# Paged attention in a four-layer block: cached values loaded page by page through SyncE's queue

## The edit

SyncE loads the values page by page too. `CacheLoads.load` reads the 16 page numbers into registers once, issues the 16 key pages, waits for the mixing of the buffer's last batch, and issues 16 value pages of 32 rows x 4 KB each. The queries (a_qk) and new values (a_vn) follow after that. GpSimd's gathers and their row numbers go, with the four small loads and two VectorE operations that made the row numbers in the setup.

```diff
-    def load_keys(self, sp, b, s, slot_free=None):
+    def load(self, sp, b, s, keys_free=None, values_free=None):
...
         for j in range(NPP):
             sp.dma_start(self.keys[s][:, j].rearrange("p h k -> p (h k)"),
                          self.d["kT_pages"][bass.ds(pages[j], 1)].rearrange("o p f -> (o p) f")).then_inc(self.k_in[s], 16)
-    def load_values(self, s, j):
-
-        self.nc.gpsimd.indirect_dma_start(self.values[s][:, j, :], None, self.d["v_rows"],
-                                          bass.IndirectOffsetOnAxis(ap=self.rows[s][:, j:j + 1], axis=0)).then_inc(self.v_in[s], 16)
+        if values_free:
+            values_free()
+        for j in range(NPP):
+            rows = slice(j % (P // PSIZE) * PSIZE, (j % (P // PSIZE) + 1) * PSIZE)
+            sp.dma_start(self.values[s][rows, j // (P // PSIZE), :],
+                         self.d["v_pages"][bass.ds(pages[j], 1)].rearrange("o k f -> (o k) f")).then_inc(self.v_in[s], 16)
...
-                        cache.load_keys(sp, b, s, None if early(b, 2) else lambda: sp.wait_ge(scored, (b - 1) * HK))
+                        if early(b, 2):
+                            cache.load(sp, b, s)
+                        else:
+                            cache.load(sp, b, s, lambda: sp.wait_ge(scored, (b - 1) * HK), lambda: sp.wait_ge(mixed, (b - 1) * HK))
                     sp.dma_start(qk[s][:], g["qk_scr"][at(b)].rearrange("o p g r -> (o p) g r")).then_inc(qk_in[s], 16)
-                    if not early(b, 2):
-                        sp.wait_ge(mixed, (b - 1) * HK)
                     sp.dma_start(vn[s][:], g["v_scr"][bass.ds(b * S, S), :]).then_inc(vn_in[s], 16)
...
-                    if 3 <= h < 3 + VCH and not early(n, HK) and not (isinstance(n, int) and n >= NU - HK):
-                        cache.load_values(1 - s, h - 3)
```

More of the change, by code:

```diff
@@ L198, in _ @@
                 sp.dma_start(g["bt"][:], d["itok_Bx16_0_63"].rearrange("b (o n) -> o (b n)", o=1)).then_inc(in_m, 16)
-                for q in range(NPP // VCH):
-                    sp.dma_start(g["vpage"][q * PSIZE:(q + 1) * PSIZE, :], d["vpages"][q:q + 1, :].to_broadcast([PSIZE, B * VCH])).then_inc(in_m, 16)
                 sp.dma_start(g["vec"][:, 0:d["vectors"].shape[1]], d["vectors"]).then_inc(in_m, 16)
@@ L210, in _ @@
                 sp.wait_ge(res_in, 16)
-                sp.wait_ge(in_m, 16 * 16)
+                sp.wait_ge(in_m, 16 * 12)
             @block.gpsimd
@@ L338, in rotary_angles @@
         tsc(g["bmask"][:, m, :], g["lens"][:, 3, :], g["cols"][:, 5 + m:6 + m], 0.5, ALU.is_equal, ALU.mult)
-    chain(nc.vector.tensor_copy(g["vpf"][:], g["vpage"][:]))
-    tsc(g["vrow"][:], g["vpf"][:], float(PSIZE), g["cols"][:, 7:8], ALU.mult, ALU.add)
     chain(nc.vector.tensor_copy(g["posf"][:], g["posi"][:]))
@@ L863, in _ @@
                 load(1, 1)
-                cache.load_keys(sp, 0, 0)
+                cache.load(sp, 0, 0)
                 def step(grp, slot, tile, n, table):
@@ L906, in _ @@
                     low_part(0, 0, k)
-                cache.take_rows(pool, 0, 0)
-                for j in range(VCH):
-                    cache.load_values(0, j)
                 rotary_steps(pool, step)
@@ L1061, in __init__ @@
         self.values = [c.sb("a_vb0", [P, VCH, HK * D])]
-        self.rows = [c.sb(f"a_vidx{n}", [P, VCH], I32) for n in range(2)]
         self.k_in, self.v_in = ([c.sem(f"att_{x}{n}") for n in range(2)] for x in ("k_in", "v_in"))
-        self.rows_taken, self.gate = c.sem("att_rows_taken"), c.sem("att_gate_pool")
+        self.gate = c.sem("att_gate_pool")
     def second_slot(self, c):
@@ L1074, in load_keys @@
             skip_runtime_bounds_check_because="the block table names pages of the cache")[1]
-        if slot_free:
-            slot_free()
+        if keys_free:
+            keys_free()
         for j in range(NPP):
@@ L1187, in step @@
                 def step(n, u, i, more):
[L1188 to L1196, removed]
+                    v = u % 2
                     pool.wait_ge(inverse, n + 1)
@@ L1203, in step @@
                         low_keys(*ahead(n, u, i, 2))
-                    if 3 <= h < 3 + VCH and not early(n, HK) and not (isinstance(n, int) and n >= NU - HK):
-                        cache.load_values(1 - s, h - 3)
                 for n in range(2):
                     low_keys(n, n, 0)
-                cache.take_rows(pool, 1, 1)
-                for j in range(VCH):
-                    cache.load_values(1, j)
                 unit_steps(pool, step)
@@ L1368, in mix @@
                     if h == 0:
-                        pe.wait_ge(v_in[s], (i + 1) * (16 * VCH))
+                        pe.wait_ge(v_in[s], (i + 1) * (16 * NPP))
                         pe.wait_ge(vn_in[s], (i + 1) * 16)
@@ L1940, in program @@
             "lens": c.sb("lens", [P, 4, B]), "vec": c.sb("vectors", [P, 2 * IT + 4 * KT]), "rows": c.sb("w3_rows", [P, IT, 3]),
-            "bt": c.sb("bt_sb", [1, B * NPP], I32), "vrow": c.sb("vrow", [P, B * VCH], I32), "lmask": c.sb("lmask", [P, KT, B]), "amask": c.sb("amask", [P, B]),
+            "bt": c.sb("bt_sb", [1, B * NPP], I32), "lmask": c.sb("lmask", [P, KT, B]), "amask": c.sb("amask", [P, B]),
             "bmask": c.sb("bmask", [P, 2, B]),
@@ L1963, in program @@
         for name, shape, dt in (("ints", [P, 4, B], I32), ("posi", [P, TT], I32), ("spos", [P, TT], F32), ("posf", [P, TT], F32),
-                                ("invf", [P, D // 2], F32), ("nw", [P, 2, D], F32), ("vpage", [P, B * VCH], I32), ("vpf", [P, B * VCH], F32),
-                                ("fr", [P, 2, TT, D // 2], F32), ("fk", [P, 2, TT, D // 2], F32)):
+                                ("invf", [P, D // 2], F32), ("nw", [P, 2, D], F32), ("fr", [P, 2, TT, D // 2], F32), ("fk", [P, 2, TT, D // 2], F32)):
             g[name] = cf_.sb("b_" + name, shape, dt)
@@ L2084, in layouts @@
     a["kT_pages"] = i["L1_cond_k_cache"].transpose(0, 3, 2, 1).reshape(PAGES, P, HK * PSIZE)
-    a["v_rows"] = i["L1_cond_v_cache"].reshape(PAGES * PSIZE, HK * D)
-    a["vpages"] = i["itok_Bx16_0_63"].reshape(B, VCH, NPP // VCH).transpose(2, 0, 1).reshape(NPP // VCH, B * VCH)
+    a["v_pages"] = i["L1_cond_v_cache"].reshape(PAGES, PSIZE, HK * D)
     a["w1_o"] = i["L1_cond_Wo"].T.reshape(HQ, P, H)
```

## The computation

```
kc = k_cache[block_table].reshape(bsz, 512, 8, 128)      # block_table: 32 x 16 page numbers, data
vc = v_cache[block_table].reshape(bsz, 512, 8, 128)
k_all, v_all = concat([kc, k]), concat([vc, v])          # 544 keys per sequence
scores = q @ k_all.T * SCALE, masked by cache_seqlens, softmax over 544 keys
o = probs @ v_all                                        # 32 query heads, 4 to one key/value head
```

## Baseline

| | |
|---|---|
| measured time, median of 3 | 1972.92 us (1969.94 to 1973.67) |
| the profiled execution: span | 1968.5 us |
| TensorE matmul busy | 1714.6 us (87%) |
| VectorE, ScalarE, GpSimd busy | 1306.8, 809.0, 822.9 us |
| two batches of attention, 1145 to 1189 us: TensorE busy | 43.92 of 44.00 us, granted clock 1.00 |
| same stretch: VectorE, ScalarE, GpSimd busy | 35.61, 31.84, 28.05 us |
| same stretch: DMA engines' busy share | 0.76 at 246 GB/s |
| GpSimd's gathers (L1089) over the kernel | 147.9 us in 128 |
| SyncE waiting at L1078 (keys) for the scores | 266.6 us in 30 waits |

### Profiler output for the unedited kernel

How to read it: one execution, slowest core, us unless ns; L and a number is a source line. 1 busy time by engine, 2 the same in 40 slices (tenths; PEclk the granted TensorE clock), 3 DMA queues, 4 the chain that set the end, 5 groups by cost and what they waited for, 6 DMA issues and landing times. The chain is left out here.

```text
span 1968.5 us, 35047 instructions
## 1 busy us (share of the span) xinstructions
PE 1714.6 (87%) x9858; PEld 1426.3 (72%) x9858; DVE 1306.8 (66%) x3397; ACT 809.0 (41%) x1772; POOL 822.9 (42%) x936
## 2 busy tenths in 40 slices
PE   0699886888888979999999999999889994759988
PEld 0688774666666769899999999988768872547777
DVE  7244445999999168777887788778535542654573
ACT  1111113333333257777777777777501111532110
POOL 1012125555555146666666666666432213551000
PEclk9899998999999989999999999999989997879999
DMA  2511245232323267777778877787354426950112
GB/s 102 194 54 53 73 152 172 88 104 85 107 86 107 102 196 244 250 256 253 238 240 252 257 247 238 250 255 242 102 153 144 133 88 252 349 171 19 56 51 91
DMA packets 217598, 319.98 MB, mean 163 GB/s; under 512 B 20195, under 2 KB 160131, under 8 KB 215236
## 3 DMA queue, kind: packets, MB, share of 16 engines
q1 hardware_dynamic: 196628, 244.02, 37.9%
q0 software_dynamic: 20912, 75.25, 11.8%
HBM read 265.11 MB, written 54.08 MB: 162 GB/s over the span
## 5 line engine op out<-in xcount | busy, mean ns | idle before, releaser
L1201 POOL TENSOR_SCALAR a_pn<-a_pr,a_rc 128x544 f32<-128x544 f32 x256 | 183.8, 718 | 249.2 <-DVE a_rc L1324 249.1
L1376 PE MATMUL a_oo<-a_ptm,a_vb 128*128 128x128 f32 x2048 | 269.8, 275 | 0.9 <-ACT a_ob L1227 0.9
L1376 PEld LDWEIGHTS a_oo<-a_ptm,a_vb 128*128 128x128 f32 x2048 | 253.1, 191 | 1.3 <-issue 1.2
L1246 ACT ACTIVATE a_pr<-a_sm,a_mx 128x544 f32<-128x544 f32 x256 | 189.7, 741 | 11.4 <-DVE a_mx L1313 10.7
L1313 DVE CUSTOM_DVE_ANT_0 a_sm<-a_sc,a_mask 128x544 f32<-128x544 f32 x256 | 182.5, 713 | 14.5 <-issue 9.5
L900 POOL TENSOR_TENSOR q_qc<-q_qn,rope 128x512 f32<-128x512 f32 x80 | 121.9, 1524 | 153.0 <-DVE q_qn L1003 153.0
L114 PE MATMUL a_sc<-a_kh,a_qh 128*128 128x256 f32 (+1 forms) x512 | 170.5, 333 | 14.1 <-DVE a_kl L1283 13.0
L1283 DVE TENSOR_TENSOR a_kl<-a_kb,a_kh 128x384 fp32r<-128x384 f32 x256 | 172.6, 674 | 0.0
L1362 PE MATMUL a_tpm<-ident_sb,a_pn 128*128 128x128 f32 x1024 | 168.9, 288 | 2.8 <-POOL a_pn L1201 2.8
L114 PE MATMUL q_acc<-q_wh,xh 128*128 128x512 f32 x384 | 159.5, 415 | 9.3 <-POOL q_wl L892 9.3
L1236 ACT ACTIVATE a_kh<-a_kb 128x512 fp32r<-128x512 f32 x256 | 160.3, 626 | 2.6 <-PEq L856 2.6
(11 more groups left out here) (295 smaller groups left out, 4091.1 us busy)
## 6 DMA issues: line engine op xcount, KB each, us to landing
a_kb<-in_kT_pages SPq DMA_DIRECT2D x512, 128.0 KB, 3.6
qk_scr<-q_st SPq DMA_DIRECT2D x80, 256.0 KB, 2.3
a_qk<-qk_scr SPq DMA_DIRECT2D x32, 640.0 KB, 6.5
gu_raw<-in_w_gu SPq DMA_DIRECT2D x33, 512.0 KB, 3.6
o_scr<-a_ob SPq DMA_DIRECT2D x32, 512.0 KB, 6.3
wo_o<-o_scr SPq DMA_DIRECT2D x8, 2048.0 KB, 8.5
e_raw<-in_w_e SPq DMA_DIRECT2D x30, 512.0 KB, 6.0
q_raw<-in_w_qkv SPq DMA_DIRECT2D x12, 1024.0 KB, 5.4
```

The costliest lines, as they stand in the source:

```text
L1201: nc.gpsimd.tensor_scalar(pn[v][:], pr[v][:], rc[:, v:v + 1], 1.0, ALU.mult, ALU.mult).then_inc(normed, 1)
L1246: nc.scalar.activation(pr[v][:], sm[v][:], ACT.Exp, bias=mx[:, v:v + 1], scale=-1.0, accum_out=den[:, v:v + 1]).then_inc(exped, 1)
L1376: nc.tensor.matmul(oo[:, v, :], vb[s][:, j, h * D:(h + 1) * D], ptm[u % 4][:, j, :], start=j == 0, stop=False)
```

## Expected

TensorE bounds attention at 22.04 us a batch; afterwards a loop of 11.0 + 8.6 + 0.2 + 6.5 = 26.3 us would, +128 us over 30 batches, or +86 us with quicker terms. Taking +112 us gave 2085 us, range 2035 to 2130 us.

## Measured

Slower: a run takes 2.1% more time than it did.

The kernel after took 2012.51 us (2007.41 to 2018.56, 4 runs), against 1971.43 us for the kernel before on the same chip (4 runs): a ratio of 1.0211, 95% interval 1.0187 to 1.0235. So the loss itself is clear; whether it is more than 2% is not. It is 41 us, where 112 us had been forecast.

The account below looks back on a forecast made before the run.

Parts of the forecast that it names:

- Taking GpSimd's gathers away gives nothing: In attention: TensorE is full, busy 43.92 of 44.00 us, and GpSimd is not the limit, so removing its gathers gains nothing.
- the shorter setup: In the setup: its shortening may give 1 or 2 us.
- The queries come late and a loop closes: In attention: queries land at 24.9 us, wanted at 20.6 us; VectorE stalls the pipeline, 26.3 us a batch against 22.04.
- The forecast loop: In attention, per batch: cast to mixing 11.0, value pages 8.6, queries' issue 0.2, landing 6.5, together 26.3 us; +128 us.
- quicker terms: In the same loop: at 0.50 us a page and a 5.7 us landing it is 24.9 us, +86 us.
- The value pages: On SyncE, between key pages and queries: 16 value pages at the keys' pace take 8.6 us more a batch.
- The queries' landing: In the loop, after SyncE issues the queries: they land 6.5 us later.
- Cast to mixing: In the loop, from the queries' cast to mixing done: 1.4 + 9.6 = 11.0 us.
- The batch of before: In attention before the change: 22.04 us from one burst of key pages to the next, 2.755 us a unit.
- The named way to no loss: In the loop: pages at 0.34 us, queries landing in 3.6 us, loop 20.2 us, about 1971 us; chance of same 0.06.

## Review

### Why the prediction's side was right and its size wrong

**The main cause.** The kernel is 41 us slower because SyncE issues the queries of the next batch behind 16 value pages which themselves wait for the mixing; the queries land too late, and VectorE, TensorE and the others stop once a batch. The same kernel with only the queries' issue moved ahead of the value pages and of that wait took 1966.25 us instead of 2012.51 us. And the kernel before, with its gathers kept and only its queries held back until 6 of 8 units of the batch were scored, took 1990.25 us instead of 1971.79 us.

**Taking GpSimd's gathers away gives nothing: right, to within 5.5 us.** TensorE was busy 43.92 of 44.00 us before the change. GpSimd lost 162 us of work and the time did not fall; with the queries put back in their place it fell by 5.5 us in 1971.79 us, and of that about 3 us lie in attention. The 1 or 2 us forecast from the shorter setup did not show: what comes ahead of attention took 1.9 us longer. The Trainium skill (DMA: Bandwidth & Descriptors, section Issuing engines are not separate DMA queues) says that transfers run on the same 16 DMA engines whoever starts them, and that another issuer saves only its issue time. The traces agree: the DMA engines moved 249 GB/s in attention with the pages from SyncE and the queries first, and 247 GB/s with the gathers. The section also calls the issue time usually small beside the transfer; here 16 issues in a row took 7.34 us on the one engine that also had to send the queries, and with the wait for the mixing ahead of them they held the queries back.

**The queries come late and a loop closes: right.** The prediction said that the batch would be set by cast to mixing, then value pages, then the queries' issue, then their landing. In the trace of after these four parts add up to the whole distance between two opening casts, 10.09 + 7.34 + 0.18 + 5.24 = 22.85 us. Four more value pages ahead of the queries made the kernel 97 us slower still, so there was no slack in the loop.

**The sizes of three terms: wrong, and all too long.** This is the step that failed. The forecast loop was 26.3 us, or 24.9 us with quicker terms, and a loss of 112 us was taken between what the two give; the loop of an undisturbed batch was 22.85 us, and the mean loop 23.58 us.

- The value pages: 8.6 us were taken, at the 0.54 us a page of one burst of key pages. They took 7.34 us, 0.46 us a page, a miss of 1.3 us. The key pages themselves went faster too, 8.10 us instead of 8.63 us.
- The queries' landing: 6.5 us were taken, the median of before. The median was 5.4 us, 5.24 us in the batch shown, a miss of 1.1 to 1.3 us. The 6.5 us belonged to another place in the order: the queries right behind the key pages. With the value pages on SyncE and the queries put back right behind the key pages, the median was 6.8 us. In the kernel before with only its queries held back until 6 units were scored, some 8 us or more behind the last key page, it was 5.4 us, with the gathers still there. So the landing went with what had been issued just ahead; what in the key pages makes it longer was not tested.
- Cast to mixing: 11.0 us were taken, from the steady batch of before, where a unit takes 2.755 us. It took 10.09 us. After the stall the first two units come faster: the casts stand at 1152.10, 1154.20 and 1156.65 us, 2.10 and 2.45 us apart. That TensorE works ahead of VectorE there and so has these units' scores ready is argued, not shown.

The batch of before was also taken a little short: 22.04 us is one stretch, and the mean of 29 was 22.27 us, which by itself is 7 us too much loss over 30 batches. A forecast loop only counts by how far it exceeds what TensorE needs anyway. A miss of 3.4 us in 26.3 us is 13% of the loop, but it is most of the 4.3 us excess that was multiplied by 30 batches. That is why modest errors in three terms, all to one side, put the time outside the range.

**What the prediction left out, to the other side.** TensorE's granted clock can fall after the stall. In three batches it did; cast to mixing then took 11.5 to 11.7 us instead of 10.1 us, so this is about 1.5 us each, 5 us of the 41 us. The landing's spread adds more, as each late one is paid in full: from issue to cast a mean of 5.75 us, where the median is 5.43 us. The mean loop, 10.28 + 7.37 + 0.18 + 5.75 us = 23.58 us, is 1.31 us above the 22.27 us of the 29 batches before (from queries' issue to queries' issue); times 29 this is 38 us of the 41 us.

**The named way to no loss did not come.** It had the pages issued at 0.34 us each and the queries landing in 3.6 us, a loop of 20.2 us. The pages went at 0.46 us and the queries landed in 5.4 us. The 0.34 us were a single transfer's own issue; a value page's own issue took 0.37 us, and the rest of the 0.46 us lies between two of them, where SyncE runs a register instruction for the address.

### What to carry to other kernels

When a load is added to a queue, look first at what stands behind it and at who waits for that: a short transfer that gates the next round belongs ahead of bulk that is needed later, and above all ahead of bulk that waits for something. Check whether the added issue closes a loop (data lands, work, wait, issue, data lands), and forecast the loss as the loop's excess over the engine that bounds the stage now; that excess is a small difference of large terms, so its range must be as wide as their errors added up. Take each term from a transfer that stands in the same place of the order: here the queries' landing was 6.5 us behind key pages and 5.4 us behind value pages. And once such a loop idles TensorE, further microseconds can cost more than their length: here 1.9 us more a batch made it 3.3 us longer, the granted clock falling in most batches.

### What the runs showed of the hardware

**The granted clock after a stall.** One batch of the kernel after, where the clock fell; TensorE's timeline shows the gap and then 8 matmuls of the mixing, before and after the clock came back.

```profile
1106.26 0.66 PE L1338 MATMUL a_tpm<-ident_sb,a_pn 128*128 128x128 f32 x4 [1.74 <-POOL a_pn L1182]
...
1108.15 1.91 PE L1352 MATMUL a_oo<-a_ptm,a_vb 128*128 128x128 f32 x8
...
1112.25 1.05 PE L1352 MATMUL a_oo<-a_ptm,a_vb 128*128 128x128 f32 x8
```

TensorE's gaps behind the queries' wait in the other two batches with a fall (747.56, 940.04), and in one without (869.68):

```profile
747.56 0.66 PE L1338 MATMUL a_tpm<-ident_sb,a_pn 128*128 128x128 f32 x4 [1.99 <-POOL a_pn L1182]
...
869.68 0.66 PE L1338 MATMUL a_tpm<-ident_sb,a_pn 128*128 128x128 f32 x4 [2.43 <-POOL a_pn L1182]
...
940.04 0.77 PE L1338 MATMUL a_tpm<-ident_sb,a_pn 128*128 128x128 f32 x4 [1.84 <-POOL a_pn L1182]
```

The windows around the first fall shown (1106.26):

```profile
1104.00:1107.00 3.00, 1.26 (x8) 0.78 (x7) 2.13 (x10) 0.80 (x2) 1.14 (x2) 1.00 0.95 315
1107.00:1112.00 5.00, 4.93 (x27) 4.44 (x27) 2.53 (x14) 2.50 (x8) 1.14 (x2) 0.66 0.93 259
1112.00:1116.50 4.50, 4.50 (x36) 4.01 (x35) 3.68 (x16) 2.84 (x7) 2.28 (x4) 1.00 0.16 48
```

TensorE was busy 1.26 of 3.00 us, and then ran part of the next 5 us at 1.2 GHz instead of 2.4 GHz: the same 8 matmuls took 1.91 us, then 1.05 us again. The Trainium skill (TensorE: Matmul & The Clock Gate, section HAM oscillation) describes this pattern, a wait for a DMA between bursts of matmuls that lets the gate close so that the next burst starts cold; these three batches agree, with a single gap each of 1.74, 1.84 and 1.99 us. In the section's example it happens at every such wait; here most batches kept the full clock. The length of the gap did not tell which batch pays: a gap of 2.43 us, where VectorE had waited 3.53 us for the queries, passed without a fall, and the one of 1.74 us, where it had waited 2.84 us, did not. The number of falls went with the waits: 3 of 29 stretches where VectorE waited 1.4 to 3.5 us a batch, and 23 of 29 where it waited 3.4 to 6.2 us (four more pages ahead of the queries, and the same count with the queries held back until 7 units were scored).

**Issue times in a row on one queue.** In the kernel after, value pages of 32 rows x 4 KB were issued every 0.46 us and key pages of 128 rows x 1 KB every 0.51 us, and at the same pace in the kernel with the queries between the two. The instructions behind these, over the whole kernel (line, operation, count: shortest, median and longest in ns):

```profile
L1077 SPq MOVE a_vb<-in_v_pages x512: 29/29/29, 311.1 to 1422.4; - x171
L1077 SPq DMA_DIRECT2D a_vb<-in_v_pages x512: 315/370/1412, 311.2 to 1422.5; - x171
...
L1071 SPq FUSED_REGOPS  x512: 37/37/43, 302.8 to 1412.5; - x171
L1071 SPq MOVE a_kb<-in_kT_pages x512: 29/29/38, 302.9 to 1412.6; - x171
L1071 SPq DMA_DIRECT2D a_kb<-in_kT_pages x512: 332/333/1631, 303.0 to 1412.6; - x171
```

A value page's own issue is the longer one (0.37 against 0.33 us), with one register instruction ahead of it where a key page has two. The rest of the spacing is gaps between these instructions. In the kernels that kept GpSimd's gathers 16 key pages took 8.4 us (median) instead of 8.10 us.

**Landing.** A value page landed in 3.4 us and a key page in 2.4 us, both 128 KB (medians). With the queries issued just ahead of the value pages, the value pages took 4.6 us and the key pages again 2.4 us.
